# Two attention stages of one fused kernel: pairs laid side by side, and the choice of experts cut in parts

**Trace summary.** One profiled execution on the slowest core, in us unless ns is written; L12 is line 12 of the kernel. 1 busy time (PEld: TensorE's weight loads), 2 busy tenths in 40 slices (PEclk: granted clock), 3 DMA queues, 4 the chain that ended last, 5 costly groups with the idle time before them and its releaser, 6 DMA issues. The chain is left out here.

```text
span 1968.7 us, 35663 instructions
## 1 busy us (share of the span) xinstructions
PE 1796.7 (91%) x12884; PEld 1290.1 (66%) x12884; DVE 1222.3 (62%) x1863; ACT 941.0 (48%) x1613; POOL 1255.2 (64%) x816
## 2 busy tenths in 40 slices
PE   5999699998999999999999978988975999998998
PEld 4888344554555555555555546666654999998998
DVE  5676566666666666756667537767752666655343
ACT  5876344434344443444434324333322567775554
POOL 3463599877788888888889734554651654435433
PEclk9999899999999999999999999999986999999999
DMA  4333322233231323332232221222336233323232
GB/s 146 107 124 125 94 50 70 59 88 97 76 86 33 97 65 76 87 76 63 56 88 67 50 92 57 81 78 82 86 99 250 44 81 93 87 44 82 40 47 40
DMA packets 92930, 160.63 MB, mean 82 GB/s; under 512 B 16188, under 2 KB 66652, under 8 KB 89428
## 3 DMA queue, kind: packets, MB, share of 16 engines
q1 hardware_dynamic: 73920, 121.69, 22.7%
q0 software_dynamic: 14592, 18.40, 5.6%
q10 hardware_dynamic: 4288, 18.81, 2.6%
HBM read 80.06 MB, written 44.71 MB: 63 GB/s over the span
## 5 line engine op out<-in xcount | busy, mean ns | idle before, releaser
L1215 ACT ACTIVATE a_pr<-a_pT 128x1024 f32<-128x1024 f32 x256 | 262.6, 1026 | 421.7 <-PE a_pT L954 421.7
L1073 DVE TENSOR_REDUCE a_row_max<-a_pG 128x2 f32<-128x1024 f32 x256 | 310.4, 1215 | 110.7 <-PE a_pG L924 110.5
L1250 POOL TENSOR_TENSOR a_total<-a_total,a_pr 128x1024 f32<-128x1024 f32 x128 | 316.2, 2470 | 16.1 <-ACT a_pr L1215 8.6
L2288 DVE TENSOR_TENSOR c_h_lo<-c_h,c_h_hi 128x256 fp32r<-128x256 f32 x288 | 151.7, 532 | 182.7 <-ACT c_h_hi L2243 178.0
L967 PE MATMUL a_pA<-a_pr,a_v 128*64 128x512 f32 x1024 | 248.1, 605 | 0.0
L2243 ACT ACTIVATE c_h<-c_pU,c_b_c 128x256 f32<-128x256 f32 x288 | 141.3, 491 | 172.0 <-PE c_pU L105 171.0
L1231 POOL TENSOR_TENSOR a_by_cos<-a_by_cos,a_swapped 128x1024 f32<-128x1024 f32 x64 | 151.6, 2369 | 105.6 <-DMA a_swapped<-a_by_sin 105.6
L1250 POOL TENSOR_TENSOR a_total<-a_pr 128x1024 f32<-128x1024 f32 x64 | 166.3, 2598 | 40.2 <-ACT a_pr L1215 40.2
L1238 POOL TENSOR_TENSOR a_qk_lo<-a_by_cos,a_qk_hi 128x1024 fp32r<-128x1024 f32 x64 | 154.7, 2418 | 2.3 <-ACT a_qk_hi L1184 2.3
L2341 POOL DMA_INDIRECT out_x<-c_y,c_ids x72 | 119.1, 1654 | 41.0 <-DVE c_y L2304 28.5
L924 PE MATMUL a_pG<-a_qk_hi 64*128 64x512 f32 x512 | 117.2, 456 | 29.9 <-ACT a_qk_hi L1184 18.5
(11 more groups left out here) (297 smaller groups left out, 4861.0 us busy)
## 6 DMA issues: line engine op xcount, KB each, us to landing
a_swapped<-a_by_sin SPq DMA_DIRECT2D x256, 128.0 KB, 2.3
a_inv_by_head<-mid_inverses SPq DMA_DIRECT2D x30, 512.0 KB, 6.5
c_raw<-in_weights ACTq DMA_DIRECT2D x5, 2048.0 KB, 8.3
c_x_t<-mid_rows SPq DMA_DIRECT2D x36, 272.0 KB, 2.8
mid_latents<-f_c_parts SPq DMA_DIRECT2D x8, 1024.0 KB, 4.7
first_latents<-mid_latents SPq DMA_DIRECT2D x8, 1024.0 KB, 5.1
f_x_t<-in_x SPq DMA_DIRECT2D x8, 512.0 KB, 3.8
mid_part<-f_out SPq DMA_DIRECT2D x16, 256.0 KB, 2.4
```

The lines of the kernel that those rows point to most:

```text
L1073: nc.vector.reduce_max(row_max[:, u % 2, :, t], pair[:], AX.X).then_inc(read, 1)
L1215: nc.scalar.activation(pr[:, n % RP, :, :], pT[:], ACT.Exp, scale=SCALE).then_inc(exp_done, 1)
L1250: nc.gpsimd.tensor_tensor(total[:, u % RT, :, :], before, pr[:, n % RP, :, :], ALU.add).then_inc(summed, 1)
L2288: nc.vector.tensor_tensor(h_lo[:, m % RH, :], h[:, m % RH, :], h_hi[:, m % RH, :], ALU.subtract).then_inc(h_lo_done[m % RH], 1)
```

**Timings so far.**

- median of 3 runs: 1969.89 us (1966.94 to 1970.7)
- profiled execution, its time and span: 1970.43 us, 1968.7 us
- mean granted TensorE clock: 0.970
- busy, whole span: PE, DVE, ACT, POOL: 1796.7, 1222.3, 941.0, 1255.2 us
- 480 to 680 us (first attention), 200 us: PE, DVE, ACT, POOL: 197.55, 129.23, 81.89, 166.13 us
- 1280 to 1360 us (second attention), 80 us: PE, DVE, ACT, POOL: 65.96, 54.87, 31.53, 43.50 us
- 1440 to 1520 us (end of the second attention), 80 us: PE; clock: 46.30 us; 0.72
- one batch of the second attention, mask to mask of block 0: 1262.49 to 1299.62 us

**Task.**

```python
x = L0_attn_x                                     # (8, 512, 256)
xn = _layernorm(x)
x = x + attn0(xn) + ffn0(xn)
xn = _layernorm(x)
x = x + attn1(xn) + experts(xn)

def attn0(x):
    h = layernorm(x) * ln_scale + ln_bias
    q, k = rope((h @ w_down_q.T) @ w_up_q.T), rope((h @ w_down_kv.T) @ w_up_k.T)
    v = (h @ w_down_kv.T) @ w_up_v.T
    return softmax(q k^T / 8) v @ w_out.T + x     # 16 heads of 64
def rope(x):                                      # along a head's 64 features
    e, o = x[..., 0::2], x[..., 1::2]
    return interleave(e * cos - o * sin, e * sin + o * cos)
def attn1(x):                                     # q, k through elu + 1, 16 heads of 16
    out = einsum('blhd,blhde->blhe', q, cumsum(k v^T))
    return (out / clip(einsum('blhd,blhd->blh', q, cumsum(k)), 1e-6)) @ Wo.T
def experts(x):
    gate = softmax(x @ Wg + bg)
    _, idx = top_k(gate, 2)
    return sum over e in idx of (relu(x @ W1[e] + b1[e]) @ W2[e] + b2[e])
```

**Change tried.** In `stage_a` even and odd features now lie side by side: the rows of the weights are no longer reordered, the tables alternate sign from partition to partition, and two transfers with a stride of two partitions swap neighbours in place of four of 32 partitions each. The swap waits for the sine product alone, and no longer for the cosine product too. VectorE's `normalise` of a group moves to units 2 and 3 of the next group (from 1 and 2), the second half of `invert` goes behind the fourth maximum, and one `normalise` stands before `negate`.

In `stage_b` the gate's work is in three parts: the bias, the maximum and the subtraction stay at the end of the batch before; `share_experts` and `compare` go to block 1 and `choose` to block 2 of the batch itself (blocks 0 and 1 in the last batch). The ranking goes to block 3 (2 in the last batch), behind `make`; all four output projections of the batch before stand in block 3, with their normalising; `norm` of the batch after next comes behind them. GpSimd's `add_chosen` moves from the start of a batch to behind its last state addition.

```diff
                 def swap(u):
-                    wait_read(sp, "qk", u)
+                    sp.wait_ge(sin_done, u + 1)
                     if u >= 1:
                         sp.wait_ge(rope_done, u)
-                    for i in range(4):
-                        to, frm = slice(32 * i, 32 * i + 32), slice(32 * (i ^ 1), 32 * (i ^ 1) + 32)
-                        sp.dma_start(swapped[to, :, :], by_sin[frm, :, :]).then_inc(swapped_in, 16)
+                    for i in range(2):
+                        sp.dma_start(swapped[i:P:2, :, :], by_sin[1 - i:P:2, :, :]).then_inc(swapped_in, 16)
...
-                    if g >= 0 and k == 2:
+                    if g >= 0 and k == 3:
                         normalise(2 * g + 1)
...
+                    if u + 1 < UNITS:
+                        maximum(u + 1, 3)
                     if g >= 0 and k == 0:
                         invert(g, 1)
+                    if g >= 0 and k == 2:
+                        normalise(2 * g)
                     if u + 1 < UNITS:
-                        maximum(u + 1, 3)
                         negate(u + 1)
-                    if g >= 0 and k == 1:
-                        normalise(2 * g)
...
+        def outs_at(b, t):
+            if b == B:
+                return (2 * t - 4, 2 * t - 3) if t >= 2 else ()
+            return range(NT) if b >= 1 and t == 3 else ()
+        def rank_at(b):
+            return 3 if b + 1 < B else 2
...
-                        if b < B and t == 2:
-                            rank(b)
                         if b + 1 < B:
                             make(b + 1, t)
+                        if b < B and t == rank_at(b):
+                            rank(b)
                         if b < B:
                             weigh(b, t)
-                        if b >= 1 and t >= 2:
-                            for i in (2 * t - 4, 2 * t - 3):
-                                project_out(b - 1, i)
+                        for i in outs_at(b, t):
+                            project_out(b - 1, i)
...
-                        if b == 0 and t == 0:
-                            choose(0)
-                        if t == 3 and b + 2 < B:
-                            norm(b + 2)
+                            if t == rank_at(b) - 2:
+                                share_experts(b)
+                                compare(b)
+                            if t == rank_at(b) - 1:
+                                choose(b)
...
-                            if t == 2:
-                                for i in range(NT // 2):
+                            if t == 3:
+                                for i in range(NT):
                                     normalise(b - 1, i)
+                        if t == 3 and b + 2 < B:
+                            norm(b + 2)
...
                 for b in range(B):
-                    add_chosen(b)
                     if b >= 1:
                         send(b - 1, 1)
...
+                    if b + 1 == B:
+                        add_chosen(b)
                     add_state(b, 2)
                     if b >= 1:
                         send(b - 1, 3)
+                    if b + 1 < B:
+                        add_chosen(b)
                     find_slots(b)
                     send(b, 0)
```

More of the change, by code:

```diff
@@ L722, in stage_a @@
         round_read = [sem(f"round_read{i}") for i in range(2)]
-        cos_done = sem("cos_done")
+        sin_done = sem("sin_done")
         swapped_in = sem("swapped_in")
@@ L1063, in rotate @@
                     if u >= 1:
-                        dve.wait_ge(swapped_in, 64 * u)
+                        dve.wait_ge(swapped_in, 32 * u)
                     if u >= 2:
                         dve.wait_ge(qk_lo_done, u - 1)
-                    nc.vector.tensor_tensor(by_sin[:], pair[:], sin[:].unsqueeze(1).to_broadcast([P, 2, S]), ALU.mult)
+                    nc.vector.tensor_tensor(by_sin[:], pair[:], sin[:].unsqueeze(1).to_broadcast([P, 2, S]),
+                                            ALU.mult).then_inc(sin_done, 1)
                     nc.vector.tensor_tensor(by_cos[:, u % 2, :, :], pair[:], cos[:].unsqueeze(1).to_broadcast([P, 2, S]),
@@ L1228, in rope @@
                 def rope(u):
-                    pool.wait_ge(swapped_in, 64 * (u + 1))
+                    pool.wait_ge(swapped_in, 32 * (u + 1))
                     wait_read(pool, "qk", u)
@@ L1421, in stage_b @@
             for t in range(NT):
-                if b < B and t == 2:
-                    number("rank", b)
                 if b + 1 < B:
                     number_slot(b + 1, t)
-                if b >= 1 and t >= 2:
-                    for i in (2 * t - 4, 2 * t - 3):
-                        number("out", b - 1, i)
+                if b < B and t == rank_at(b):
+                    number("rank", b)
+                for i in outs_at(b, t):
+                    number("out", b - 1, i)
         def wait_filled(eng, *what):
@@ L1777, in weigh_experts, with share_experts @@
                     step(b, 3, nc.vector.tensor_tensor(lg[:], lg[:], over(top, by_e), ALU.subtract))
+                def share_experts(b):
+                    by_e = [P, NT, NE]
                     dve.wait_ge(gate_exp, b + 1)
@@ L1781, in weigh_experts, with compare @@
                     step(b, 6, nc.vector.tensor_tensor(gate[:], gate[:], over(tot, by_e), ALU.mult))
-                def choose(b):
-                    if b >= 1:
-                        dve.wait_ge(slot_step, SLOT * b)
+                def compare(b):
                     for t in range(NT):
@@ L1792, in choose @@
                     step(b, 7, last)
+                def choose(b):
+                    if b >= 1:
+                        dve.wait_ge(slot_step, SLOT * b)
                     for t in range(NT):
@@ L1822, in make @@
                         weigh_experts(b)
-                        choose(b)
                 dve.sem_inc(ln_step, LN_ALL)
@@ L1856, in _ @@
                                 invert(b - 1)
-                            if t == 2:
-                                for i in range(NT // 2):
+                            if t == 3:
+                                for i in range(NT):
                                     normalise(b - 1, i)
+                        if t == 3 and b + 2 < B:
+                            norm(b + 2)
                         if b + 1 < B:
                             make(b + 1, t)
-                        if b == B and t == 3 or 1 <= b < B and t == 2:
+                        if b == B and t == 3:
                             for i in range(NT // 2, NT):
@@ L1866, in _ @@
                             count_tiles()
-                        if b >= 1 and t >= 2:
-                            for i in (2 * t - 4, 2 * t - 3):
-                                add_out(b - 1, i)
+                        for i in outs_at(b, t):
+                            add_out(b - 1, i)
                         if t == 2 and b + 2 < B:
@@ L1965, in _ @@
                     for t in range(NT):
-                        if t == 2:
-                            take_ranks(b)
                         if t == 3 and b + 2 < B:
@@ L1971, in _ @@
                             make(b + 1, t)
+                        if t == rank_at(b):
+                            take_ranks(b)
                         take_out(b, t)
@@ L2383, in rope_tables @@
     c, s = np.cos(freqs), np.sin(freqs)
-    return (np.ascontiguousarray(np.concatenate([c, c, c, c])).astype(np.float32),
-            np.ascontiguousarray(np.concatenate([s, -s, s, -s])).astype(np.float32))
+    two = lambda e, o: np.tile(np.stack([e, o], 1).reshape(DH, S), (2, 1)).astype(np.float32)
+    return two(c, c), two(s, -s)
 def neg_blocks():
@@ L2418, in lay_out @@
 def lay_out(a):
-    even, odd = np.arange(0, DH, 2), np.arange(1, DH, 2)
-    rows = (DH * np.arange(H0)[:, None] + np.concatenate([even, odd])[None]).ravel()
     by_chunk = lambda m: m.reshape(-1, P, m.shape[-1]).transpose(1, 0, 2).reshape(P, -1)
@@ L2433, in lay_out @@
         "wd_t": down.reshape(2, P, KC, P).transpose(3, 2, 0, 1).reshape(P, -1),
-        "wq_t": a["L0_attn_w_up_q"][rows].T,
-        "wk_t": a["L0_attn_w_up_k"][rows].T,
+        "wq_t": a["L0_attn_w_up_q"].T,
+        "wk_t": a["L0_attn_w_up_k"].T,
         "wv_t": a["L0_attn_w_up_v"].T,
```

**Outcome.** The edit hardly moved the run time (-0.35%).

The changed kernel takes 1964.41 us (median of 16 runs) against 1970.88 us (16 runs). The ratio is 0.9965, with a 95% interval of 0.9948 to 0.9982, so about 7 us were won where 18 were forecast. (One execution of the changed kernel took 7325.62 us; it has no part in the ratio.) The profiled execution took 1966.11 us.

A forecast was written before the change was run, and what follows sets the result against it. TensorE was taken to bound the first attention, and two TensorE gaps behind VectorE's work to be what the second could win. Sum: 1970 - 8 - 19 + 5 + 4 = 1952 us, range 1934 to 1968.

The forecast's parts named there:

- 8 us won in the first attention: First attention: most of TensorE's 6.0 us of waits for row maxima in 400 us goes, about 8 us over 870.
- two gaps of TensorE: Second attention, per batch: 1.34 us before the output projection and 1.44 before the next transposes go; 19 us over 7 batches.
- a burst of VectorE: Second attention, end of a batch: VectorE's bunched work costs about 1 us, times 5 batches, so 5 us.
- 4 for the last batch: Second attention, last batch: without projections to hide behind, it carries its own choice of experts, 4 us more.
- the normalise goes into gaps in which VectorE waits for TensorE: First attention: normalise leaves places ahead of a maximum or after the negate for VectorE's gaps; part of the 8 us.
- the later second half of the inversion was put at nothing: First attention, second half of invert behind the fourth maximum: the prediction's sum has no term for it.
- GpSimd's shorter wait for the swap is worth almost nothing: First attention: GpSimd's 42.9 us of waits in 400 us for the swapped copy are mostly slack; shortening them gains almost nothing.
- The prediction's way to a slower kernel: Late strided swaps (0.2 us in 64 units), last-batch choice (10 us at the end), gaps only moved: 1990 us; slower 0.08.
- The feared wait: Second attention, last batch: its own choice of experts comes ahead of the ranking and dispatch of rows, holding them up.

**Why the prediction was wrong.**

The forecast was 1952 us with a range of 1934 to 1968: 8 us won in the first attention and 10 in the second (19 for two gaps of TensorE, less 5 for a burst of VectorE and 4 for the last batch). The measured time, 1964.41 us against 1970.88, lies in the range and on the forecast side, but the gain is little over a third of the one forecast. That it lies in the range is luck: in the traces the first attention lost 20.0 us where 8 were to be won, and the second gave 20.6 us where 10 were.

**The main cause: two moves of VectorE's work in the first attention each cost about 20 us, and ate most of the gain of the rest.** One puts the second `normalise` of a group (the multiply of its outputs by the inverted sums) from unit 2 into unit 3 of the next group's four units; the other puts the second half of `invert` behind the fourth row maximum of unit 0. With both put back, and all else as changed, the kernel took 1926.73 us, 0.9762 of the time before; the whole change stands at 0.9965. With only the second `normalise` of a group back in unit 2 it stood at 0.9879, with only the second half of the inversion back ahead of the fourth maximum at 0.9866. So the two cost 17 to 23 us each and 40 us together, with some 4 to 6 us of uncertainty in each ratio.

**The step that failed first: that the normalise goes into gaps in which VectorE waits for TensorE.** It was true of one of the two of a group. The first one gained: with the swaps as changed and the other two moves undone, putting it from unit 1, behind `negate`, into unit 2, ahead of it, took the ratio from 0.9833 to 0.9762. The second still stands ahead of a maximum, now in unit 3, and the projection of the outputs waits for it in the same unit. The sum had no price for it at all. Undisturbed it takes 1.21 us; here it took 2.52 us, because in 14 of 15 groups it starts 0.94 to 0.96 us into a GpSimd sum and ends only 1.08 us after that sum. TensorE then waited 1.52 us in unit 3 of a batch's eight units (0 to 7) and 1.00 us in unit 7. With GpSimd made to wait until the normalise is done, the normalise took 1.21 us in the same place, TensorE's wait in unit 3 fell to 0.23 us, and the kernel took 1952.29 us (0.9882). Place and length together made the loss: in the fastest kernel the same instruction takes 2.77 to 2.80 us in five of seven units 2, and TensorE waits 3.0 us there over seven batches, where the changed kernel has 16.5 us of such waits in units 3 and 7.

The Trainium skill, page "SBUF — State Buffer", section "Who interferes with whom", calls the port pair that VectorE and GpSimd share an exclusive lock; its section "SBUF: two separate sides" says that the one that starts first keeps it for its whole instruction, and counts a VectorE instruction with two SBUF inputs among those that need it against a GpSimd instruction that reads SBUF. The trace agrees: the 23 of 30 normalises that began inside a GpSimd instruction all ended 1.08 to 1.09 us after it, whereas VectorE's product of queries and keys with the sine, which takes one of its inputs from PSUM, took 1223 to 1225 ns in all 64 units, 62 of which met a GpSimd instruction.

**The second step that failed: the later second half of the inversion was put at nothing, without a reason.** It went behind the fourth maximum. That sent the spread of the inverses (two transfers of 512 KB) 1.8 us later, counted from the start of unit 0, while the swap of queries and keys that follows started 1.1 us earlier. The distance between the two issues fell from 5.0 to 2.0 us in most groups, and the swap's packets started only when the spread's were nearly through: it landed 6.1 to 8.1 us after its issue, where 2.4 us is the median of all swaps. GpSimd, then ScalarE's copy, then TensorE waited: unit 1, the second of a batch's eight, took 15.66 us in place of 13.55 (medians), and with the inversion put back 13.37.

The Trainium skill, page "SBUF — State Buffer", section "Can I just issue two DMAs to hit both halves?", says that all transfers of a kernel run on the same 16 engines and that two at once serialize. The trace agrees, with about 6.3 us for a swap behind the spread against a median of 2.4 us over all swaps.

**That GpSimd's shorter wait for the swap is worth almost nothing does not hold as a rule.** Its wait is slack in most units, but in unit 1 the swap ends the unit: there the next unit starts 4.3 to 4.4 us after GpSimd's rotation starts, in the kernel before (batch 1: 9.19 and 13.55 us from the unit's start) and in the changed one (11.53 and 15.87 us). TensorE stood 8.6 us in unit 1 for what comes behind that rotation, over batches 1 to 7 of the kernel before, and 17.4 us in the changed one. The swaps alone, with VectorE's order as before, were worth some 7 us (0.9833 against 0.987 with only the second attention changed), but the intervals of the two ratios overlap a little. The prediction's way to a slower kernel had the strided transfers land later than the contiguous ones; that is hardly seen, as the median from issue to landing is 2.4 us and was 2.3 us.

**The second attention was right in its main mechanism and too small.** TensorE's two gaps, before the output projections and before the next transposes, are gone, as reasoned. They were read from one batch as 1.34 and 1.44 us and counted seven times, 19 us; over the whole stage of the kernel before they are 6.3 and 7.2 us, each in five batches, 13.5 us. Less the 5 us for VectorE's burst the forecast for the batches was 14 us, and batches 1 to 6 together fell by 12.3 us. With this stage's change alone the ratio was 0.987, 26 us, and the changed trace shows 20.6 us from first to last mask where 10 were forecast. Two terms were off. Batch 0 fell from 31.6 to 26.4 us, which was not in the sum: before, two choices of experts fell between its first mask and the next batch's, its own 3.2 us of VectorE's steps and the next batch's 3.8 us, and now one does. And the last batch, forecast to grow by 4 us, fell by 3.0 us (first to last mask, 21.98 to 19.01). The feared wait is there: its ranking comes 13.0 us after its first mask in place of 10.7, and TensorE stands 1.69 us for it. But the experts started 3.1 us sooner after that batch's first mask (56.6 in place of 59.7 us). Timelines of TensorE in the last batch, the kernel before:

```profile
1457.25 3.65 PE L1630 MATMUL b_pG<-b_wo,b_o 128*128 128x256 f32 x8 [3.28 <-DVE b_o L1757]
...
1501.19 1.08 PE L2188 MATMUL c_pX<-first_ident,ahead_xm 128*128 128x128 f32 x4 [3.94 <-PEq L1439]
```

and the changed kernel:

```profile
1452.50 0.38 PE L1647 MATMUL b_pG<-b_sel,b_lower 128*128 128x32 f32 x2 [1.69 <-POOL b_prior L2031]
...
1496.11 1.09 PE L2205 MATMUL c_pX<-first_ident,ahead_xm 128*128 128x128 f32 x4 [3.94 <-PEq L1448]
```

The 3.28 us for the first two projections in block 2 are gone, which is more than the 1.69 us. That this is what made the last batch shorter, and the single choice batch 0, was read from the traces, not tried by itself.

**What to carry to other kernels.**

Price an instruction at the place where it will land, not at its median: look there for what the other engine has in flight on the same memory, and for who waits behind it. A move that looks free because it only swaps two instructions also moves every transfer that hangs on them; write down the issue times of the transfers around it and look which of them now meet. And when a change is made of many moves, cut the units of the loop by their place in it: three of eight units grew here, with two causes, while TensorE's busy time stood still.

**What was not expected of the hardware.**

A VectorE multiply of 128x1024 with both inputs in SBUF took between 1.2 and 3.5 us, by where in a GpSimd instruction it began; where the GpSimd instruction behind it came second, that one took 3.2 to 3.4 us in place of 2.4 (changed kernel). Groups by tile, the kernel before, where 18 of 30 took under 1.26 us, nearly all of them begun in the last 0.2 us of a GpSimd instruction or with none in flight:

```profile
L1094 DVE TENSOR_TENSOR a_att<-a_att,a_inv_by_head x30: 1206/1218/3460, 301.7 to 1124.6; 128x1024 f32<-128x1024 f32 x30
```

The one that comes second stands for what is left of the other's instruction, so holding GpSimd back, 2.89 us of standing in place of 0.64, which looks like a waste, won 16 us.
